# A vision transformer's encoder loop: new step lists for five engines, a later table load, a wider transposition of maxima

### Which function is being tuned?

```python
h = jnp.concatenate([cls, tok], axis=1) + pos_embed
for i in range(DEPTH):                                   # 4
    y = layernorm(h, ln1_w[i], ln1_b[i])
    qkv = (y @ qkv_w[i] + qkv_b[i]).reshape(B, NTOK, 3, HEADS, hd)   # 197 tokens, 8 heads of 16
    qkv = qkv.transpose(2, 0, 3, 1, 4)
    q, k, v = (qkv[0], qkv[1], qkv[2])
    attn = jax.nn.softmax(jnp.einsum('bhnd,bhmd->bhnm', q, k) * scale, axis=-1)
    o = jnp.einsum('bhnm,bhmd->bhnd', attn, v)
    o = o.transpose(0, 2, 1, 3).reshape(B, NTOK, DIM)    # 128
    h = h + (o @ proj_w[i] + proj_b[i])
    y = layernorm(h, ln2_w[i], ln2_b[i])
    y = jax.nn.gelu(y @ fc1_w[i] + fc1_b[i], approximate=False)
    h = h + (y @ fc2_w[i] + fc2_b[i])
return layernorm(h, norm_w, norm_b)
```

### What does the change do?

`SET_UP` and `FIRST_USED` change the buffers that are filled once ahead of the loop. The lists of all four kinds of round are replaced for TensorE, ScalarE, VectorE and the transfer queue; `ROUND`, which five rounds of eight play, is shown. The load of the logarithm's and exponential's table moves from behind the last GELU to the front of the next step that uses that table. The maxima lie in a wider buffer, and each of the four matmuls that transpose them takes 128 columns of it as weights in place of 8; the rows read afterwards are the same 8.

```diff
 ROUND = {
     "PE": steps("""
-        ~b-1-7 ~fc1b-0 ~neg-0 ~b-1-1 ~b-1-4 ~fc2-0 ~v-1 c-0-2 c-0-3 ~proj-1 c-0-1 var1-0 ~b-1-6 c-0-0 ~var2-1 ~b-1-2
-        w-0-1 ~b-1-3 w-0-0 ~fc1a-1 ~b-1-0 ~fc1b-1 k-0 ~b-1-5 c-0-7 ~fc2-1 ~neg-1 c-0-4 c-0-5 q-0 c-0-6 w-0-2 b-0-4
-        c-1-0 w-0-3 c-1-3 v-0 c-1-2 c-1-1 var1-1 b-0-6 w-1-1 b-0-2 w-1-0 c-1-6 proj-0 c-1-7 b-0-1 q-1 c-1-4 var2-0
-        b-0-0 c-1-5 k-1 b-0-5 w-1-3 b-0-3 fc1a-0 b-0-7 w-1-2"""),
+        ~b-1-4 ~fc2-0 c-0-2 ~v-1 c-0-1 c-0-3 ~proj-1 var1-0 c-0-0 ~b-1-2 ~var2-1 ~b-1-3 w-0-0 w-0-1 ~b-1-5 ~b-1-0
+        ~fc1a-1 ~fc1b-1 ~b-1-6 k-0 ~fc2-1 c-0-7 c-0-5 ~neg-1 v-0 c-0-4 q-0 c-0-6 w-0-2 b-0-4 c-1-0 w-0-3 c-1-3
+        var1-1 c-1-2 b-0-6 b-0-2 w-1-1 c-1-1 c-1-7 proj-0 c-1-6 q-1 b-0-1 b-0-0 w-1-0 c-1-4 var2-0 b-0-5 k-1 c-1-5
+        b-0-7 fc1b-0 b-0-3 w-1-2 b-1-7 w-1-3 neg-0 fc1a-0 b-1-1"""),
     "ACT": steps("""
-        ~geb-0 ~nmt-0 ~lnd-1 ~rd-1 sq1-0 exp-0-2 exp-0-3 exp-0-1 ~sq2-1 ln1-0 exp-0-0 ~ln2-1 ~rs2-1 rs1-0 ~gea-1
-        ~geb-1 khi-0 exp-0-7 ~nmt-1 exp-0-4 exp-0-5 qhi-0 exp-0-6 sq1-1 oa-0 exp-1-0 exp-1-3 exp-1-2 exp-1-1 lnd-0
-        rd-0 ln1-1 rs1-1 exp-1-6 exp-1-7 sq2-0 qhi-1 exp-1-4 ln2-0 rs2-0 exp-1-5 khi-1 gea-0 oa-1"""),
+        ~rd-1 exp-0-2 sq1-0 exp-0-1 exp-0-3 ~sq2-1 exp-0-0 ln1-0 ~ln2-1 ~rs2-1 rs1-0 ~gea-1 ~geb-1 khi-0 exp-0-7
+        ~nmt-1 exp-0-5 exp-0-4 qhi-0 exp-0-6 oa-0 sq1-1 exp-1-0 exp-1-3 exp-1-2 lnd-0 ln1-1 rd-0 rs1-1 exp-1-1
+        exp-1-7 exp-1-6 sq2-0 qhi-1 exp-1-4 ln2-0 rs2-0 khi-1 exp-1-5 geb-0 oa-1 nmt-0 gea-0 lnd-1"""),
...
-            nmax = two("nmax", [P, IMG, 2, HEADS], F16)
+            nmax = two("nmax", [P, 3 * IMG * 2 * HEADS + P // 2], F16)
...
-                                    last = pe.matmul(ps[0:HEADS, c0:c0 + tn], nmax[p][0:tn, b, t, :], idh_s[0:tn, 0:tn],
+                                    h0 = HEADS * (2 * b + t)
+                                    last = pe.matmul(ps[:, c0:c0 + tn], nmax[p][0:tn, h0:h0 + P], idh_s[0:tn, 0:tn],
                                                      start=True, stop=True)
...
-                def next_table(steps, i):
-
-                    for k in range(1, len(steps) + 1):
-                        step = steps[(i + k) % len(steps)][1][0]
-                        if step in ("gea", "geb"):
+                def table_left(steps, i):
+
+                    for r, x in (BODY["ACT"] + steps[:i])[::-1]:
+                        if x[0] in ("gea", "geb"):
                             return "gelu"
-                        if step in NORM_STEPS:
+                        if x[0] in NORM_STEPS:
                             return "norm"
 
                 def play(at, steps):
                     for i, (r, x) in enumerate(steps):
                         step, p = x[0], x[1]
                         s, l1, l2 = r % 2, layer(r, 0), layer(r, 1)
+                        if step in NORM_STEPS and table_left(steps, i) == "gelu":
+                            act.preload_act_table_set(NORM_SET)
...
-                            if next_table(steps, i) == "norm":
-                                act.preload_act_table_set(NORM_SET)
...
-                            dve.tensor_reduce(nmax[p][0:tn, b, t, 4 * g:4 * g + 4].rearrange("p (a c) -> p a c", c=2),
+                            h0 = HEADS * (2 * b + t) + 4 * g
+                            dve.tensor_reduce(nmax[p][0:tn, h0:h0 + 4].rearrange("p (a c) -> p a c", c=2),
```

More of the change, by code:

```diff
@@ L32 @@
 ONE_ROW = 4 * HD
-SET_UP = 39
+SET_UP = 33
 GW = 4 * 2 * HD + HD
@@ L82 @@
     "PE": steps("""
[L83 to L87, removed]
+        ~v-1 ~fc2-0 ~b-1-4 c-0-2 varn-0 c-0-1 ~proj-1 c-0-3 c-0-0 xcz-0 ~b-1-3 ~b-1-2 ~var2-1 emb-0 varz-0 w-0-0
@@ L88 @@
+        ~b-1-5 ~b-1-6 ~fc1a-1 ~fc1b-1 w-0-1 ~b-1-0 c-0-6 u-0 var1-0 c-0-4 c-0-5 ~neg-1 ~fc2-1 c-0-7 q-0 k-0 w-0-2
+        w-0-3 c-1-0 c-1-3 varn-1 c-1-2 v-0 c-1-1 c-1-7 w-1-1 b-0-4 xcz-1 emb-1 varz-1 b-0-6 c-1-6 proj-0 w-1-0 b-0-2
+        b-0-1 var1-1 u-1 c-1-4 c-1-5 var2-0 b-0-0 b-0-5 k-1 q-1 b-0-7 w-1-2 fc1b-0 b-0-3 b-1-7 fc1a-0 w-1-3 neg-0"""),
     "ACT": steps("""
-        ~geb-0 ~nmt-0 ~lnd-1 sqn-0 ~rd-1 exp-0-2 lnn-0 rsn-0 exp-0-1 sqz-0 exp-0-0 ~sq2-1 lnz-0 sq1-0 rsz-0 exp-0-3
-        ~ln2-1 ~rs2-1 ln1-0 rs1-0 ~geb-1 ~gea-1 khi-0 exp-0-4 ~nmt-1 exp-0-5 sqn-1 qhi-0 exp-0-6 lnn-1 exp-0-7 rsn-1
@@ L91 @@
-        exp-1-2 oa-0 exp-1-3 exp-1-0 sqz-1 lnd-0 rd-0 lnz-1 rsz-1 exp-1-1 sq1-1 exp-1-7 sq2-0 exp-1-6 ln1-1 rs1-1
-        ln2-0 rs2-0 exp-1-5 khi-1 exp-1-4 qhi-1 geb-0"""),
+        ~rd-1 sqn-0 exp-0-2 lnn-0 rsn-0 exp-0-1 exp-0-3 exp-0-0 ~sq2-1 ~ln2-1 ~rs2-1 sqz-0 lnz-0 rsz-0 sq1-0 ~gea-1
+        ~geb-1 exp-0-6 ln1-0 rs1-0 exp-0-4 ~nmt-1 exp-0-5 exp-0-7 sqn-1 khi-0 qhi-0 oa-0 exp-1-0 exp-1-3 lnn-1
+        exp-1-2 rsn-1 exp-1-1 exp-1-7 lnd-0 rd-0 sqz-1 lnz-1 rsz-1 exp-1-6 sq1-1 sq2-0 ln1-1 rs1-1 exp-1-4 exp-1-5
@@ L93 @@
+        ln2-0 rs2-0 khi-1 qhi-1 geb-0 oa-1 gea-0 nmt-0"""),
     "DVE": steps("""
-        ~red-0-3 ~red-0-7 ~red-1-1 ~ob-1 ~red-1-7 ~swap-1 ~fadd-0 ~red-1-4 ~vcp-1 ~on-1 ~red-1-2 ho-0 ~padd-1
-        ~red-1-6 xcc-0 hadd-0 ~red-1-0 yz-0 ~red-1-3 ~y2-1 uadd-0 y1-0 ~red-1-5 klo-0 ~fadd-1 qlo-0 red-0-4 ho-1
-        vcp-0 xcc-1 ob-0 swap-0 hadd-1 on-0 red-0-6 yz-1 padd-0 red-0-2 uadd-1 red-0-1 y1-1 red-0-0 red-0-5"""),
+        ~vcp-1 ~fadd-0 ~on-1 ~red-1-4 ho-0 ~padd-1 xcc-0 ~red-1-2 ~red-1-3 ~y2-1 hadd-0 ~red-1-5 yz-0 ~red-1-6
@@ L97 @@
+        ~red-1-0 uadd-0 y1-0 ~fadd-1 qlo-0 klo-0 ob-0 swap-0 vcp-0 ho-1 xcc-1 red-0-4 on-0 hadd-1 red-0-6 yz-1
+        padd-0 red-0-2 red-0-1 uadd-1 y1-1 red-0-0 red-0-5 y2-0 klo-1 red-0-7 qlo-1 red-0-3 red-1-7"""),
     "POOL": steps("""
@@ L99 @@
     "SP": steps("""
-        ~negd-0 ~stack-1 ~negd-1 ksave-0 ud-0 qsave-0 stack-0"""),
+        ~stack-1 ~negd-1 ksave-0 qsave-0 stack-0"""),
 }
@@ L104 @@
     "PE": steps("""
[L105 to L109, removed]
+        ~fc2-0 ~b-1-1 ~b-1-4 ~v-1 varn-0 c-0-2 c-0-0 ~proj-1 c-0-3 xcz-0 c-0-1 ~var2-1 emb-0 varz-0 ~b-1-2 ~b-1-3
@@ L110 @@
+        w-0-1 ~fc1a-1 ~fc1b-1 ~b-1-6 ~b-1-0 u-0 var1-0 ~b-1-5 w-0-0 c-0-7 ~fc2-1 k-0 c-0-5 v-0 c-0-6 ~neg-1 c-0-4
+        varn-1 w-0-2 w-0-3 c-1-0 c-1-3 q-0 c-1-2 xcz-1 c-1-1 w-1-1 c-1-6 c-1-7 varz-1 w-1-0 b-0-4 b-0-2 emb-1 proj-0
+        b-0-6 c-1-4 u-1 var1-1 b-0-1 b-0-5 w-1-3 var2-0 b-0-0 q-1 k-1 c-1-5 b-0-7 fc1b-0 b-0-3 w-1-2 b-1-7 neg-0
+        fc1a-0"""),
     "ACT": steps("""
-        ~gea-0 ~nmt-0 ~oa-1 sqn-0 lnn-0 ~lnd-1 ~rd-1 rsn-0 exp-0-2 sqz-0 exp-0-3 ~sq2-1 lnz-0 rsz-0 sq1-0 ~ln2-1
@@ L112 @@
-        ~rs2-1 exp-0-0 ln1-0 ~gea-1 ~geb-1 exp-0-1 rs1-0 exp-0-7 ~nmt-1 sqn-1 khi-0 exp-0-6 exp-0-4 exp-0-5 lnn-1
-        qhi-0 rsn-1 exp-1-1 exp-1-0 exp-1-2 oa-0 exp-1-3 sqz-1 lnd-0 rd-0 exp-1-4 lnz-1 rsz-1 sq1-1 exp-1-6 sq2-0
-        exp-1-7 ln1-1 rs1-1 exp-1-5 ln2-0 qhi-1 rs2-0 khi-1 geb-0"""),
+        ~lnd-1 sqn-0 ~rd-1 lnn-0 rsn-0 exp-0-2 exp-0-0 ~sq2-1 exp-0-1 ~ln2-1 sqz-0 exp-0-3 ~rs2-1 lnz-0 rsz-0 ~gea-1
+        sq1-0 ~geb-1 ln1-0 rs1-0 exp-0-7 khi-0 exp-0-5 sqn-1 ~nmt-1 exp-0-4 exp-0-6 lnn-1 oa-0 rsn-1 exp-1-0 exp-1-3
@@ L115 @@
+        exp-1-2 qhi-0 exp-1-1 sqz-1 exp-1-6 exp-1-7 lnz-1 lnd-0 rsz-1 rd-0 sq1-1 exp-1-4 sq2-0 ln1-1 rs1-1 ln2-0
+        rs2-0 qhi-1 khi-1 exp-1-5 geb-0 oa-1 nmt-0 gea-0"""),
     "DVE": steps("""
-        ~klo-1 ~y2-0 ~qlo-1 ~red-0-7 ~red-0-3 ~red-1-6 ~red-1-7 ~fadd-0 ~ob-1 ~swap-1 ~red-1-1 ~vcp-1 ~on-1 ho-0
-        ~padd-1 ~red-1-2 xcc-0 hadd-0 ~red-1-4 yz-0 ~red-1-5 ~y2-1 uadd-0 ~red-1-3 ~red-1-0 ~fadd-1 y1-0 klo-0 ho-1
-        qlo-0 vcp-0 ob-0 red-0-4 swap-0 xcc-1 hadd-1 on-0 red-0-2 yz-1 padd-0 red-0-6 red-0-0 uadd-1 y1-1 red-0-5
@@ L119 @@
-        red-0-1"""),
+        ~ob-1 ~swap-1 ~fadd-0 ~red-1-4 ~red-1-1 ~vcp-1 ~on-1 ho-0 ~padd-1 xcc-0 ~y2-1 hadd-0 ~red-1-2 ~red-1-3 yz-0
+        ~red-1-6 ~red-1-0 uadd-0 y1-0 ~red-1-5 ~fadd-1 klo-0 vcp-0 ho-1 ob-0 xcc-1 qlo-0 swap-0 yz-1 red-0-4 on-0
+        red-0-2 hadd-1 padd-0 red-0-6 uadd-1 red-0-1 y1-1 red-0-5 red-0-0 y2-0 qlo-1 red-0-7 klo-1 red-0-3 red-1-7"""),
     "POOL": steps("""
@@ L122 @@
     "SP": steps("""
-        ~hod-0 ~ksave-1 ~negd-0 ~ud-1 ~embd-0 ~qsave-1 ud-0 ~embd-1 ~stack-1 ~hod-1 ~negd-1 ksave-0 qsave-0 stack-0"""),
+        ~embd-0 ~hod-1 ~hod-0 ~embd-1 ~negd-0 ~ksave-1 ~ud-0 ~qsave-1 ~stack-1 ~negd-1 ksave-0 ~ud-1 qsave-0 stack-0"""),
 }
@@ L127 @@
     "PE": steps("""
[L128 to L131, removed]
+        ~b-1-1 ~b-1-4 ~fc2-0 c-0-2 ~v-1 c-0-1 c-0-3 ~proj-1 var1-0 c-0-0 ~b-1-2 ~var2-1 ~b-1-3 w-0-0 w-0-1 ~b-1-5
+        ~b-1-0 ~fc1a-1 ~fc1b-1 ~b-1-6 k-0 ~fc2-1 c-0-7 c-0-5 ~neg-1 v-0 c-0-4 q-0 c-0-6 w-0-2 b-0-4 c-1-0 w-0-3
+        c-1-3 var1-1 c-1-2 b-0-6 b-0-2 w-1-1 c-1-1 c-1-7 proj-0 c-1-6 q-1 b-0-1 b-0-0 w-1-0 c-1-4 var2-0 b-0-5 k-1
+        c-1-5 b-0-7 fc1b-0 b-0-3 w-1-2 b-1-7 w-1-3 neg-0 fc1a-0 b-1-1"""),
     "ACT": steps("""
-        ~oa-1 ~gea-0 ~nmt-0 ~lnd-1 ~rd-1 sq1-0 exp-0-2 exp-0-3 exp-0-1 ~sq2-1 ln1-0 exp-0-0 ~ln2-1 ~rs2-1 rs1-0
```

(41 more changed lines are left out.)

### Where does the old version spend its time?

One profiled execution on the slowest core, in us unless ns is written; L12 is line 12 of the kernel. 1 busy time (PEld: TensorE's weight loads), 2 busy tenths in 40 slices (PEclk: granted clock), 3 DMA queues, 4 the chain that ended last, 5 costly groups with the idle time before them and its releaser, 6 DMA issues. The chain is left out here.

```text
span 6306.4 us, 133555 instructions
## 1 busy us (share of the span) xinstructions
PE 5607.0 (89%) x42444; PEld 3168.8 (50%) x42444; DVE 4241.6 (67%) x8477; ACT 4771.4 (76%) x8082; POOL 836.2 (13%) x929
## 2 busy tenths in 40 slices
PE   5999999899999999999989899999999999978687
PEld 3444444444444444444444444444444444447576
DVE  6676767676767767676767676767767676734566
ACT  3787878787878778787878787878788787845554
POOL 0000000000000000000000000000000000005667
PEclk8999999999999999999999999999999999989899
DMA  2323232322322232323232222322232323243275
GB/s 60 94 62 96 66 88 68 87 73 71 89 74 79 69 90 66 94 64 90 70 91 68 76 79 75 87 75 81 69 92 64 94 64 96 77 107 109 81 222 180
DMA packets 548812, 541.40 MB, mean 86 GB/s; under 512 B 53933, under 2 KB 518184, under 8 KB 538855
## 3 DMA queue, kind: packets, MB, share of 16 engines
q1 hardware_dynamic: 531492, 503.80, 29.6%
q0 software_dynamic: 13088, 26.26, 1.2%
q10 hardware_dynamic: 3510, 2.13, 0.1%
HBM read 370.52 MB, written 160.81 MB: 84 GB/s over the span
## 5 line engine op out<-in xcount | busy, mean ns | idle before, releaser
L1117 DVE TENSOR_REDUCE nmax<-psA 69x4 f16<-69x788 f32 (+1 forms) x2058 | 1984.9, 972 | 772.8 <-PE psA L836 723.9
L989 ACT ACTIVATE prob<-psA 69x788 f32<-69x788 f32 (+1 forms) x2064 | 1651.4, 820 | 406.3 <-PE psA L849 302.4
L849 PE MATMUL psA<-qst,kst 65*128 65x197 f16 (+1 forms) x8256 | 1035.5, 255 | 218.9 <-DMA qst<-nmT 96.3
L1074 POOL TENSOR_TENSOR keo<-ksp,half_s 128x394 f16<-128x394 f16 x512 | 421.6, 846 | 4999.6 <-ACT ksp L1025 4999.6
L849 PEld LDWEIGHTS psA<-qst,kst 65*128 65x128 f16 (+1 forms) x8256 | 693.9, 107 | 738.4 <-issue 389.0
L868 PE MATMUL psO<-prob,vals 128*32 128x197 f32 (+1 forms) x16512 | 923.6, 342 | 13.0 <-ACT prob L989 1.9
L836 PE MATMUL psA<-keo,qsp 32*128 32x394 f16 (+1 forms) x4112 | 680.3, 346 | 95.9 <-issue 45.0
L836 PEld LDWEIGHTS psA<-keo,qsp 32*128 32x128 f16 (+1 forms) x4112 | 204.0, 98 | 924.5 <-issue 610.0
L868 PEld LDWEIGHTS psO<-prob,vals 128*32 128x32 f32 (+1 forms) x16512 | 438.6, 111 | 318.6 <-issue 170.5
L878 PE MATMUL psD<-sq,mean_s 128*128 128x394 f32 x1302 | 578.5, 527 | 11.0 <-ACT sq L955 10.9
L960 ACT ACTIVATE rstd<-psD,eps_s 128x394 f32<-128x394 f32 x651 | 380.2, 584 | 172.9 <-PE psD L878 171.8
(11 more groups left out here) (202 smaller groups left out, 7177.7 us busy)
## 6 DMA issues: line engine op xcount, KB each, us to landing
qst<-qk_dram SPq DMA_DIRECT2D x514, 197.0 KB, 3.5
kst<-qk_dram SPq DMA_DIRECT2D x1028, 98.5 KB, 3.3
patches<-x SPq DMA_DIRECT2D x66, 1176.0 KB, 7.0
qk_dram<-ksp SPq DMA_DIRECT2D x256, 197.0 KB, 2.4
qk_dram<-qsp SPq DMA_DIRECT2D x256, 197.0 KB, 2.9
wpk<-wp SPq DMA_DIRECT2D x106, 321.0 KB
xin<-xs_dram SPq DMA_DIRECT2D x106, 132.0 KB
ho_dram<-ho SPq DMA_DIRECT2D x68, 197.0 KB, 4.2
```

The source lines that it names most:

```text
L849: last = pe.matmul(psA[0:tn, m, j // 2, (j % 2) * TOK:(j % 2 + 1) * TOK], kst[s][p][0:ONE_ROW + 1, 4 * g + j, b * TOK + t0:b * TOK + t0 + tn],
L989: act.activation(prob[0:tn, n % 4, :, :].rearrange("p (a c) n -> p a c n", c=2), psA[0:tn, slot_of(at, r, ("c", p, n)), :, 0:2 * TOK].rear ...
L1074: last = pool.tensor_tensor(keo[p][:, :, e, :], ksp[p][:, 0, :].rearrange("p (b t) -> p b t", b=IMG), half_s[:, e:e + 1].unsqueeze(2).to_b ...
L1117: dve.tensor_reduce(nmax[p][0:tn, b, t, 4 * g:4 * g + 4].rearrange("p (a c) -> p a c", c=2), psA[0:tn, slot_of(at, r, ("b", p, n)), :, 0:2 ...
```

### What were the times without the change?

| what | value |
|---|---|
| time, median of 3 runs (lowest to highest) | 6340.61 us (6319.35 to 6342.98) |
| the profiled execution's own time | 6308.26 us |
| its span | 6306.4 us |
| TensorE matmul busy in the span | 5607.0 us (89%) |
| ScalarE busy | 4771.4 us (76%) |
| VectorE busy | 4241.6 us (67%) |
| GpSimd busy | 836.2 us (13%) |
| ScalarE table loads | 275 + 260 in the encoder's two lines, 1283 ns each |

### What was predicted before the run?

TensorE's own queue was taken to set the pace in steady rounds, stopping where its list runs ahead of another engine or transfer. 70 + 50 - 10 = 110 us off 6340.6 gave 6230 us, range 6130 to 6330.

### Faster or slower?

Change in run time: -7.9%.

The new kernel takes 5842.55 us (median of 4 runs, 5825.34 to 5855.53) where the kernel before took 6341.8 us in the same session (4 runs): a ratio of 0.9212, 95% interval 0.9172 to 0.9252. That is 499 us less; 110 were forecast.

A forecast was written before the change was run, and what follows sets the result against it.

The forecast's parts named there:

- Two waits are worth 162 us, and 70 of it comes back: TensorE's waits for the row of maxima and VectorE's key pass: 162 us over the loop, some 70 us expected back.
- the row of maxima leaves 1.28 us earlier: ScalarE: the 1.28 us table load between GELU and nmT moves behind nmT, so the row leaves earlier; within the 70 us.
- 0.1 us for each of 8 changes of array use, half of it shown: TensorE's repeated round: 38 changes become 30; about 100 us over 128 rounds at 0.1 us each, 50 us expected to show.
- The 10 us that I charged for the wider transposition: TensorE's transposition of the maxima over 128 columns loads more weights, costing some 10 us in all.
- The rival: TensorE waits 0.4 us more each round for exponentials or loop's end, array-use changes cost next to nothing: about 6390 us; slower 0.12.

### Why was the prediction right in direction and wrong in size?

The kernel became 499 us faster (6341.8 to 5842.55 us). The forecast was 110 us, with a range that ended at 210: right direction, under a quarter of the size. The gain lies in the loop of 16 iterations, and an iteration became 29.2 us shorter (338.0 to 308.9, mean of fifteen). TensorE's waits that the trace names gave 10.0 us of it (24.3 to 14.4), time that a clock below full withheld at most 8.2 (10.1 to 1.9; at most, because TensorE also waited in part of that time), and TensorE's own time between the starts of its instructions the remaining 11.0. Over 16 iterations these are 159, up to 131 and 176 us; the forecast had put 70, nothing and 40 us for them.

So the main cause is not one item. The largest that a run shows by itself is the order of the transfer queue: with an order like the new one in the second and third round put alone into the kernel before, it took 6096.92 us in place of 6317.16, 220 us less: of 13.2 us an iteration 6.6 are waits and up to 6.6 the clock. The later table load, put alone into the kernel before, took 180 us off (6137.26 us), mostly waits. Neither of the two shortened TensorE's own time by more than 0.4 us an iteration, which leaves the new lists of the engines for its 11.0 us: by elimination, as no run takes the lists apart. Whether the two gains add up was not run either; together their waits fell by 13.9 us an iteration, more than the 10.0 of the new kernel, whose lists brought waits of their own.

**"Two waits are worth 162 us, and 70 of it comes back" was the first step that failed.** Both waits did vanish: 11.7 us for the row of maxima and 7.6 us for VectorE's key pass in 650 us of the loop, neither of which has a line in the new kernel's same stretch. New waits took back more than I had discounted: 7.9 us an iteration, mostly for exponentials (3.3) and GELU (2.9), leaves 2 us of the 9.9 that the two were worth. What made the total 10.0 all the same are waits that I had left out, 7.9 us an iteration, the largest of them those for keys and patches (5.0 us before, 0.3 after). Their lines, 2.9 us for patches and 3.9 us for keys at the longest, stood in the same list of waits, and I read neither the lists of the first rounds nor the transfer queue's.

**The cause of the waits for keys and patches was the queue's order.** The stacked keys of the second round were asked for behind a store whose data came 18 us after the step ahead of it was issued (3217.36 to 3235.47 us), and behind a patch load of 1176 KB. With only the queue's steps reordered, both waits were gone and the loop's iteration fell from 338.0 to 324.8 us, while the repeated round stayed at 36.46 us.

**The clock was missing from the sum.** Behind each of these waits of 2.8 to 3.9 us the granted clock fell: 0.89 of full speed over 16 us and 0.84 over 10 us, a mixture of the two levels of 2.4 and 1.2 GHz, so that the same weighted sums took 1.42 us in place of 0.88. The run's mean clock rose from 0.956 to 0.978, at most 149 us in the whole run. With the queue reordered alone the same stretches ran at 1.00, and the run's mean was 0.972. The Trainium skill's page "TensorE: Matmul & The Clock Gate", section "What's actually happening", says that the clock of the array follows how busy it has been; the trace agrees (0.99 in the stretch with the wait, 0.84 in the one behind it). The wait of 3.9 us there was thus worth up to 1.6 us more, (1 - 0.84) x 10.

**The table load was read rightly and priced too low.** I said that the row of maxima leaves 1.28 us earlier, and counted it as part of the 70 us. In the kernel before, the later load alone took 180 us off: the row's transfer as a wait fell from 11.7 to 2.0 us in 650 us, the key pass from 7.6 us to none, and the round from 36.47 to 35.26 us. The wait for the key pass I had put down to the order of TensorE's list; it went with that list unchanged, since the load had also stood in front of ScalarE's high part of the keys, for which VectorE's pass waits. In the new kernel the load back in its old place costs 52 us, less than 180; that the new lists leave other work between these steps is the likely reason, which no run shows.

**The step "0.1 us for each of 8 changes of array use, half of it shown" failed in its size.** A change is counted where a 32-row step, a 32-column step or one on the full array meets one of another kind. TensorE's own time in a repeated round fell by 1.5 us (34.52 to 33.00), at full clock in both kernels, where 50 us over 128 rounds had meant 0.4. The price was about right where I had read it: a dense product takes 0.68 us between two score groups and 0.08 to 0.09 us more for each 32-row or 32-column neighbour. But I count 16 such neighbours of dense products in the old repeated round and 12 in the new, which is some 0.35 us and not 1.5. And the price does not hold for every change: putting two changes back with the 8-column transposition cost 5 us in the whole kernel, within the intervals.

By the kind of step, dense products give 0.84 us of the 1.5 (14.49 to 13.65), maxima 0.44 (4.74 to 4.30), transpositions 0.17 and the value products 0.14, scores and weighted sums nothing. Part of the 0.84 is no change of array use either: with the later load alone, under the old lists, dense products had fallen to 13.98 us already, while scores rose by as much, so these figures hold waits too short for the trace's list. The maxima gain from pairs: two maxima steps in different rows take the time of one, 0.28 us, and renumbered into the same rows such a pair took 0.44 us. The old round has one pair of neighbouring maxima steps, the new one four, of which two went by in the time of one. The Trainium skill's page "TensorE: Matmul & The Clock Gate", section "Part 3: Packing small matmuls — row/col tiling", says that matmuls whose tiles lie in different row groups overlap; the trace agrees, with 0.28 us against 0.44. The kernel's time rose by only 13 us through the renumbering, inside the intervals, since one of the three pairs had not overlapped before and another had a wait behind it. How much of the 1.5 us each cause holds stays open.

**The 10 us that I charged for the wider transposition were not there.** No row had given them. Undoing the width changed the time by 5 us, which the intervals don't separate from nothing, and the round's own time by 0.04 us.

**The rival did not come about.** It had new waits for exponentials or at the loop's end outweigh the rest. New waits for exponentials did appear, 0.60 us in a round, but the round's waits fell from 1.95 to 1.27 us in all, and the pause at the loop's end did not grow (2.7 to 3.2 us, 3.7 to 3.9 before).

### What carries over to other kernels?

Read the waits of the whole loop period, those that come once in an iteration too, and follow each to the queue that caused it: a step that waits in an ordered transfer queue holds back every transfer behind it, and here the order of two of its lists alone was worth 3.5%. Price a wait of a few microseconds on TensorE with the slower clock behind it, from the granted clock of the stretch that follows: with the queue reordered alone, the clock gave back up to as much as the waits, 6.6 us each in an iteration. A table load belongs behind the work that needs no table, if another engine waits for that work (here 2.7%), and the gain of such a move is read from everything that hangs on the delayed step, not from its own 1.28 us. Before you put a cost down to the step that follows, compare rows that have the same step ahead.

### What was not expected of the hardware?

- Two 32-row matmul steps in different rows of the array cost TensorE the time of one: 0.28 us for both, 0.44 us when they share rows, one step alone 0.26 to 0.29 us.
- Four matmuls with 128 columns of weights cost no more than with 8: 0.20 against 0.27 us from start to start, and the round's own time the same (33.00 and 33.04 us).
- A dense product's cost depends on both neighbours: 0.68 us between two score groups, 0.76 to 0.78 with a maxima step on one side, 0.87 with a weighted sum ahead and a maxima step behind.
- Behind a wait of 3.9 us the clock stayed low for part of the next 10 us (granted 0.84), though TensorE was busy in all of them (10.00 of 10.00 us).
